# Selecting the conditioning weights on TensorE, and the first stage ordered by batch

## The diff under test

The subjects and a key come as one tile of 128 partitions, and the table lies in 128 partitions too. VectorE makes one one-hot tile; TensorE multiplies it with the table in 32 products of 32x32 weights into banks 0 to 3, and ScalarE and VectorE copy two banks each into `wrow`, for all groups. The bias is selected by four more products into bank 4. VectorE, not ScalarE, copies the transposed halves, which take turns in banks 5, 6 and 7. The condition of a group is issued batch by batch, with one transposed half of the group two before after batch 0 and the other after batch 2, and the router of the group three before after batch 1. Both halves of the router use bank 4. The store of conditioned rows goes ahead of the first expert loads for six groups, where it was four, and `sw2` is loaded behind x.

```diff
@@ -100,14 +107,10 @@
         tword = at("tword", [1, WORDS], I32)
 
         early = [base[0]]
-        tabr = at("tabr", [P, CH, E], F32, early)
-        hot = at("hot", [P, TILES, E], F32, early)
         wrow = at("wrow", [P, TILES, CH], F32, early)
-        prod = at("prod", [P, GT, CH, E], F32, early)
+        hot = at("hot", [P, QUADS, BATCH], F32, early)
         early[0] = base[0] + 4 * KC * SHARED * 4
-        front = at("front", [P, TILES + E], I32, early)
-        pick = at("pick", [E, BATCH + CH + 2], I32, early)
-        hot_out = at("hot_out", [E, BATCH], F32, early)
+        pick = at("pick", [P, S_COLS], I32, early)
         xtr_last = at("xtr_last", [P, GT, D], F32, early)
         bias = at("bias", [P, TILES], F32, early)
...
@@ -290,18 +293,17 @@
 
         ident = cst[:, C_ID:C_ID + P]
 
-        def picks(t0, t1):
-            shape = [P, t1 - t0, CH, E]
-            return (tabr[:, :, :].unsqueeze(1).broadcast_to(shape),
-                    hot[:, t0:t1, :].unsqueeze(2).broadcast_to(shape))
+        def picked_of(r):
+            return bank[r][:, 0:D].rearrange("p (d t) -> p t d", t=TILES)
+
+        def turned_in(i, c):
+            return bank[5 + (i * KC + c) % 3]
 
         block = ctx.enter_context(nc.Block())
 
 
         @block.sync
         def _(sp):
-            sp.dma_start(tabr[:, :, :].rearrange("p j e -> p (j e)"), table).then_inc(s("table_in"), 16)
-
             sp.dma_start(xres[:, 0:2, :], x_t[0][:, 0:2, :]).then_inc(x_first[0], 16)
             sp.dma_start(cst[:, 0:C_BLK], consts[:, 0:C_BLK]).then_inc(s("shapes_in"), 16)
             def load_x(g):
@@ -318,16 +320,16 @@
             for g in range(1, 5):
                 load_x(g)
             sp.dma_start(swst[:, :], sw13).then_inc(s("sw_in"), 16)
-            sp.dma_start(sw2st[:, :], sw2).then_inc(s("sw_in"), 16)
             for g in range(5, GROUPS):
                 load_x(g)
+            sp.dma_start(sw2st[:, :], sw2).then_inc(s("sw2_in"), 16)
             sp.dma_start(cst[:, C_BLK:C_COLS], consts[:, C_BLK:C_COLS]).then_inc(s("const_in"), 16)
             sp.dma_start(idi[:, :], adapters.partition_broadcast(P)).then_inc(s("ids_in"), 16)
-            for g in range(4):
+            for g in range(6):
                 keep(g)
             load_expert(0)
             load_expert(1)
-            for g in range(4, GROUPS):
+            for g in range(6, GROUPS):
                 keep(g)
             load_expert(2)
             load_expert(3)
...
@@ -380,15 +382,12 @@
             pool.wait_ge(s("c_prep"), 2)
             pool.memset(segm[:, :, 0:1], 0.0).then_inc(s("c_prep"), 1)
             pool.memset(gate4[:, :, :, :], 0.0).then_inc(s("gate_spread"), 1)
-            pool.wait_ge(s("pick_in"), 16)
-            pool.tensor_scalar(hot_out[:, :], pick[:, 0:BATCH], pick[:, BATCH + CH:BATCH + CH + 1].bitcast(F32),
-                              pick[:, BATCH + CH + 1:].bitcast(F32), ALU.is_equal, ALU.mult).then_inc(s("out_ready"), 1)
             pool.wait_ge(s("gate_in"), 32)
             pool.wait_ge(s("gate_spread"), 1)
             for m in range(HALF):
                 pool.tensor_copy(gate4[:, :, m, m * E:(m + 1) * E], gatew[:, :, :]).then_inc(s("gate_spread"), 1)
 
-            pool.wait_ge(s("sw_in"), 32)
+            pool.wait_ge(s("sw_in"), 16)
             for k in range(KC):
                 pool.tensor_copy(sw13h[:, k, :], swst[:, k * 2 * SHARED:(k + 1) * 2 * SHARED]).then_inc(s("sw_hi"), 1)
             def shared_x_hi(i):
@@ -397,6 +396,7 @@
                                  ).then_inc(s("xs_hi"), 1)
 
             shared_x_hi(0)
+            pool.wait_ge(s("sw2_in"), 16)
             pool.tensor_copy(sw2h[:, :, :].rearrange("p a b -> p (a b)"), sw2st[0:SC, :]).then_inc(s("sw_hi"), 1)
...
@@ -467,7 +467,6 @@
         def _(act):
 
 
-            act.dma_start(front[:, :], front_in).then_inc(s("front_in"), 16)
             act.dma_start(pick[:, :], pick_in).then_inc(s("pick_in"), 16)
             act.dma_start(xres[:, 2:GT, :], x_t[0][:, 2:GT, :]).then_inc(x_first[1], 16)
...
@@ -490,22 +489,19 @@
                 act.activation(x_hi_of(i).rearrange("p a b -> p (a b)"), xT_of(i)[:, :, :].rearrange("p a b -> p (a b)"),
                                ACT.Copy).then_inc(s("xs_hi"), 1)
 
-            def keep_xT(i):
-                for c in range(KC):
-                    act.wait_ge(s("T_done"), i * KC + c + 1)
-                    act.activation(xT_of(i)[:, c, :], bank[6 + c][:, :], ACT.Copy).then_inc(s("xtT_ready"), 1)
-
             def keep_raw(h):
                 act.wait_ge(s("raw_done"), h + 1)
-                act.activation(lraw[:, h, :], bank[4 + h][:, 0:P], ACT.Copy).then_inc(s("raw_kept"), 1)
-
-            act.wait_ge(s("bias_made"), 1)
-            act.activation(bias[:, :], bank[5][:, 0:TILES], ACT.Copy).then_inc(s("bias_ready"), 1)
-            conditioned(0)
-            for g in range(1, GROUPS):
+                act.activation(lraw[:, h, :], bank[4][:, h * P:(h + 1) * P], ACT.Copy).then_inc(s("raw_kept"), 1)
+
+            def weight_rows(r):
+                act.wait_ge(s("picked"), r + 1)
+                act.activation(wrow[:, :, r * E:(r + 1) * E], picked_of(r), ACT.Copy).then_inc(s("rows_ready"), 1)
+
+            weight_rows(0)
+            weight_rows(1)
+            for g in range(GROUPS):
                 conditioned(g)
-                keep_xT(g - 1)
-                if g == HALF + 1:
+                if g == HALF + 2:
                     keep_raw(0)
             def shared_silu(i, c, buffers=hidden_s):
...
@@ -542,7 +538,6 @@
             act.wait_ge(s("xt_ready"), TILES)
             act.wait_ge(s("bias_ready"), 2)
             routed_weight_hi(0)
-            keep_xT(GROUPS - 1)
             act.wait_ge(kept_early[1], 16)
             shared_silu(0, 0)
...
@@ -717,26 +712,20 @@
                 dve.wait_ge(s("c_link"), links[0])
 
 
-            dve.wait_ge(s("front_in"), 16)
-            def one_hot_rows(t0, t1):
-                shape = [P, t1 - t0, E]
-                dve.tensor_tensor(hot[:, t0:t1, :], front[:, t0:t1].unsqueeze(2).broadcast_to(shape),
-                                  front[:, TILES:].bitcast(F32).unsqueeze(1).broadcast_to(shape), ALU.is_equal
-                                  ).then_inc(s("hot_ready"), 1)
-
-            one_hot_rows(0, GT)
-
-            selected = [0]
-
-            def weigh_rows(t0, t1):
-                link(dve.tensor_tensor(prod[:, 0:t1 - t0], *picks(t0, t1), ALU.mult))
-
-            def add_rows(t0, t1):
-                dve.tensor_reduce(wrow[:, t0:t1, :].rearrange("p t j -> p (t j)"),
-                                  prod[:, 0:t1 - t0].rearrange("p t j e -> p (t j) e"), AX.X, ALU.add
-                                  ).then_inc(s("rows_ready"), 1)
-                selected[0] += 1
-                dve.wait_ge(s("rows_ready"), selected[0])
+            dve.wait_ge(s("pick_in"), 16)
+            shape = [P, QUADS, BATCH]
+            dve.tensor_tensor(hot[:, :, :], pick[:, S_IDS:S_IDS + BATCH].unsqueeze(1).broadcast_to(shape),
+                              pick[:, S_KEY:S_KEY + QUADS].bitcast(F32).unsqueeze(2).broadcast_to(shape), ALU.is_equal
+                              ).then_inc(s("hot_ready"), 1)
+
+            def weight_rows(r):
+                dve.wait_ge(s("picked"), r + 1)
+                dve.tensor_copy(wrow[:, :, r * E:(r + 1) * E], picked_of(r)).then_inc(s("rows_ready"), 1)
+
+            def keep_xT(i):
+                for c in range(KC):
+                    dve.wait_ge(s("T_done"), i * KC + c + 1)
+                    dve.tensor_copy(xT_of(i)[:, c, :], turned_in(i, c)[:, :]).then_inc(s("xtT_ready"), 1)
 
             def shared_x_lo(i):
                 dve.wait_ge(s("xs_hi"), i + 1)
@@ -747,12 +736,6 @@
                 dve.tensor_tensor(x_lo_of(i).rearrange("p a b -> p (a b)"), xT_of(i)[:, :, :].rearrange("p a b -> p (a b)"),
                                   x_hi_of(i).bitcast(F32).rearrange("p a b -> p (a b)"), ALU.subtract).then_inc(s("xs_split"), 1)
 
-            dve.wait_ge(s("table_in"), 16)
-            dve.wait_ge(s("hot_ready"), 1)
-            weigh_rows(0, GT)
-            add_rows(0, GT)
-            one_hot_rows(GT, TILES)
-            dve.wait_ge(s("hot_ready"), 2)
             def shared_weight_lo(k):
                 dve.wait_ge(s("sw_hi"), k + 1)
                 if k < KC:
@@ -763,12 +746,19 @@
                                       sw2h[:, :, :].bitcast(F32).rearrange("p a b -> p (a b)"), ALU.subtract
                                       ).then_inc(s("sw_split"), 1)
 
-            for i in range(1, GROUPS):
-                weigh_rows(i * GT, (i + 1) * GT)
-                add_rows(i * GT, (i + 1) * GT)
+            weight_rows(2)
+            weight_rows(3)
+            dve.wait_ge(s("bias_made"), 1)
+            dve.tensor_copy(bias[:, :], bank[4][:, 0:TILES]).then_inc(s("bias_ready"), 1)
+            for i in range(4):
+                keep_xT(i)
             shared_weight_lo(0)
```

(150 more changed lines are left out.)

## The program it belongs to

```python
w = weights[subjects]                      # (128, 32, 32)
cond = einsum('bct,bcd->bdt', x, w) + bias[subjects][:, :, None]
xt = cond.reshape(4096, 256)
scores = softmax(xt @ gate_w.T)            # 8 experts
top_w, top_idx = top_k(scores, 2)
y = sum_e dense_w[:, e] * ((silu(xt @ w1[e].T) * (xt @ w3[e].T)) @ w2[e].T)
z = (silu(xt @ sw1.T) * (xt @ sw3.T)) @ sw2.T
x = x + y + z
x = x + L1_ffn(L1_cond(x))
```

## Baseline

| what | value |
|---|---|
| time, median of 3 (lowest, highest) | 420.39 us (419.45, 420.82) |
| span of the profiled execution | 417.6 us |
| TensorE busy | 408.6 us (98%) |
| VectorE busy | 313.4 us (75%) |
| ScalarE busy | 248.9 us (60%) |
| GpSimd busy | 190.2 us (46%) |
| chain that ended last, share of the span | TensorE 83%, VectorE 9%, ScalarE 5% |

### Its profile

The page is one execution under the profiler, slowest core; times in us unless marked ns, Lnnn a source line. Parts: engine busy times, 40 slices in busy tenths (PEclk is TensorE's granted clock), DMA queues, the critical chain, the costliest instruction groups (busy, mean ns, idle before and its releaser), DMA issues.

```text
span 417.6 us, 8680 instructions
## 1 busy us (share of the span) xinstructions
PE 408.6 (98%) x2947; PEld 332.7 (80%) x2947; DVE 313.4 (75%) x733; ACT 248.9 (60%) x552; POOL 190.2 (46%) x194
## 2 busy tenths in 40 slices
PE   8999999999999999999999999999999999999996
PEld 5668788888899999999999998885665756657564
DVE  6997999997976766665666654859678786787855
ACT  3996566475356565556556554238467484674955
POOL 4410079701764454454445105637566575765110
PEclk9999999999999999999999999999999999999999
DMA  8999200000365655556565423312232232322102
GB/s 247 372 389 360 78 0 2 1 2 9 100 195 160 171 158 164 156 174 164 149 181 158 107 76 99 89 51 65 79 111 88 64 115 74 117 88 64 50 27 76
DMA packets 37290, 50.44 MB, mean 121 GB/s; under 512 B 4504, under 2 KB 30496, under 8 KB 37248
## 3 DMA queue, kind: packets, MB, share of 16 engines
q1 hardware_dynamic: 29904, 31.76, 22.6%
q0 software_dynamic: 6480, 17.70, 16.0%
q10 hardware_dynamic: 864, 0.43, 0.4%
HBM read 32.18 MB, written 17.69 MB: 119 GB/s over the span
## 4 chain that ended last, share of the span: by engine, by line
PE 83%; DVE 9%; ACT 5%; DMA 1%; issue 1%; ACTq 0%; DVEq 0%
PE bank L1181 17%; PE bank L1183 16%; PE bank L1182 16%; PE bank L1456 13%; PE bank L1471 6%; PE bank L1345 4%; PE bank L1384 2%; PE bank L1383 2%; PE bank L1365 2%; ACT xtr L482 2%; PE bank L1422 2%; ACT xtT L496 2%; DVE hsl L802 1%; DVE hsf L795 1%; DMA xres<-in_x 1%
## 5 line engine op out<-in xcount | busy, mean ns | idle before, releaser
L419 POOL DMA_INDIRECT xg<-kept,perm x71 | 68.5, 965 | 82.9 <-PE bank L1345 49.9
L1456 PE MATMUL bank<-h,wg 128*128 128x512 fp8e4 x256 | 61.9, 380 | 0.2 <-ACT ff L662 0.2
L426 POOL DMA_INDIRECT ga<-slots_out,slot x32 | 32.2, 1005 | 37.6 <-SPq L358 21.2
L1181 PE MATMUL bank<-w13h,xgl 128*128 x142 | 48.9, 344 | 0.1
L1003 DVE TENSOR_TENSOR hrl<-bank,hrh 128x256 fp32r<-128x256 f32 (+1 forms) x36 | 15.2, 421 | 44.2 <-ACT hrh L601 44.2
L1456 PEld LDWEIGHTS bank<-h,wg 128*128 128x128 fp8e4 x256 | 22.6, 98 | 31.5 <-ACT ff L662 12.5
L1183 PE MATMUL bank<-w13h,xgh 128*128 x142 | 45.5, 320 | 0.0
L1182 PE MATMUL bank<-w13l,xgh 128*128 x142 | 45.5, 320 | 0.0
L660 ACT ACTIVATE gel<-bank 128x512 bf16<-128x512 f32 x64 | 39.7, 620 | 6.7 <-PE bank L1456 3.5
L426 POOL DMA_INDIRECT gb<-slots_out,slot x32 | 37.9, 1184 | 9.8 <-issue 9.8
L408 POOL TENSOR_SCALAR places<-cst,placef 128x72 f16<-128x72 f32 x28 | 26.0, 948 | 33.0 <-DVE placef L890 33.0
(11 more groups left out here) (199 smaller groups left out, 1165.0 us busy)
## 6 DMA issues: line engine op xcount, KB each, us to landing
slots_out<-yr SPq DMA_DIRECT2D x35, 256.0 KB, 2.1
xres<-in_x SPq DMA_DIRECT2D x7, 512.0 KB, 8.9
kept<-xtr SPq DMA_DIRECT2D x7, 512.0 KB, 8.3
out_x<-fin SPq DMA_DIRECT2D x6, 512.0 KB, 2.8
w13raw<-in_rw SPq DMA_DIRECT2D x8, 352.0 KB, 5.8
w2raw<-in_rw SPq DMA_DIRECT2D x8, 256.0 KB, 6.5
wgst<-in_wgate SPq DMA_DIRECT2D x16, 128.0 KB
xg<-kept,perm POOLq DMA_INDIRECT x71
```

What stands on the lines that cost most here:

```text
L419: pool.indirect_dma_start(out=xg[i % GATHERS][:, j, :], out_offset=None, in_=kept, in_offset=bass.IndirectOffsetOnAxis(perm[:, 2 * i + j:2 ...
L426: pool.indirect_dma_start(out=buf[:, g % 2, j, :], out_offset=None, in_=slots_out, in_offset=bass.IndirectOffsetOnAxis(slot[:, k, g * GT + ...
L1181: pe.matmul(dst, al, bh, start=first, stop=False, skip_group_check=True)
L1456: ins = pe.matmul(bank[bk][:, :], wg8[:, kk, half, c * P:(c + 1) * P], h8[:, k, kk, :], start=(kk == 0), stop=(kk == KC - 1))
```

## Expected

TensorE alone was to set the first stage's pace: +4 us for the cut condition, less 1.5 gained, +0.6 for the start, sum +3.1, less about 1 for work done ahead; 422.3 us predicted, range 417 to 426.

## Measured

New time over old: 1.0565, so slower.

The changed kernel takes 443.76 us (median of 4, 442.64 to 444.68) against 420.24 for the kernel before (median of 4, the three runs above and one more): a ratio of 1.0565, 95% interval 1.0549 to 1.0582, so 5.6% slower. The profiled execution spans 441.8 us, where it was 417.6.

What follows compares the result with a forecast made beforehand.

Steps and rivals of the forecast that it cites:

- The side: Whole kernel: slower, 422.3 us predicted; chances 0.53 for slower, 0.14 for the same, 0.33 for faster.
- the lost overlap: First stage: the 16 condition products, side by side in 0.73 us, are cut by batch; alone, each part costs about 0.5.
- The strongest way to the other side: First stage: condition parts overlap with transposes and router, TensorE about 2.0 us per group, kernel 417.5; faster had chance 0.33.
- 3.1 us per group: First stage, TensorE: 0.6 for parts 3 and 0, twice 0.5, 0.9 for transposes, 0.57 for the router; 2.45 before.
- the term most short: First stage, each group: the eight transposes of both halves were taken at 0.9 us.
- +4 for the first: First stage: cutting the condition makes groups 3.1 against 2.45 us, +4 us over six groups, before 1.5 gained.
- 3.1 less about 1: Whole kernel: terms sum to +3.1 us; about 1 off for what ScalarE and VectorE have done ahead at stage end.
- start the first condition 0.6 us later: Kernel start: one-hot, 32 products and four copies put the first condition near 7.2 us, where it was 6.56.
- gain 1.5 us from relieved copies: First stage: TensorE's waits for ScalarE end, 0.15 x 7 = 1 us, plus 0.5 waited before the router at 28.13.
- 0.15 was predicted: First stage: TensorE waits some 0.15 us per group for ScalarE, which the relieved copies would remove.

## Looking back

### Why the prediction was wrong

**The main cause.** In the new order TensorE's work for a group is six pieces: single batches of the condition (four of its 16 small products each), with full-array work between them. In that order TensorE, once at 1.2 GHz, the lower of its two clock levels, stays there until the last single batch of the first stage is through. The kernel before with only this order changed took 450.9 us; the changed kernel with the condition of a group issued whole, and its two transposed halves together behind it, took 423.4 us, so the order carries 20.3 of the 23.5 us that were lost. The clock is on record in the trace of the changed kernel with the old number of warm-up products (products of ones that no one reads, 48 before and 22 in the change), which took 442.6 us: the same pieces take 0.56 to 0.59 us at a granted clock of 1.00 and 1.01 to 1.05 at 0.50. The clock is 0.50 there from 12.6 to 50 us; the last single batch starts at 44.47.

**The side and the lost overlap were right.** It was predicted that the pieces lose the overlap of the 16 products and that TensorE, not ScalarE or VectorE, sets the pace. Both hold. The strongest way to the other side, that the parts of the condition overlap with the work around them and a group falls to 2.0 us, did not come: each piece starts a full piece's length behind the one before. TensorE was predicted to need 3.1 us per group; at the high level the pieces measure 0.56 for a single batch, 0.59 for a pair of batches and for a transposed half and 0.57 for a router, so six make about 3.5, an estimate from those. That is 1.0 above the old 2.45, where 0.65 was predicted; the term most short is the transposes, two halves of 0.59 where 0.9 was taken for both.

**The step that failed is the clock.** The prediction took every duration from the steady part of the kernel before, where TensorE ran at its high level, and took that level for given in the new order. The measured group is 6.15 us: 1.0 of the extra 3.7 is the cutting, net of the waits that the change removed, the other 2.7 the level. Over six to seven groups that makes 6 to 7 and 16 to 19 us. The forecast had +4 for the first and nothing for the second, hence 422.3 for 443.8, and a range that ended at 426 (its own terms, 3.1 less about 1 on 420.39, add up to 422.5). A sign stood early in the trace of the kernel before:

```profile
10.38 1.97 PE L1204 MATMUL bank<-cst,xtr 128*128 128x128 f32 x8
```

Eight transposes take 1.97 here, and 1.09 at 15.76. So the engine was slow there and something in the stage made it fast; the question what the new order would do to that was not asked.

**The order decides the way back, not the fall.** With the old number of warm-up products the clock fell to 0.50 near 12 us in both orders, each time soon after a wait for x. With the condition whole the short times were back at 15.95; with it cut, at 50. In the kernel before with the new order the clock fell already between 7 and 8 us, before any condition was cut, and stayed at 0.50 until 62.

**A full busy line does not mean a high clock.** From 14 to 48 us of the changed kernel with the old number of warm-up products TensorE is busy 34.00 of 34.00 us, at a granted clock of 0.50. Its weight loads are busy 14.98 of these, and 14.85 in the same stretch of the changed kernel, where the kernel before has 8.09 of the 14.00 us from 14 to 28. In the changed kernel:

```profile
24.76 0.63 PEld L1208 LDWEIGHTS bank<-xtT,gate 128*32 128x32 f32 x16 [0.81 <-DVE xtT L728]
...
26.78 0.71 PEld L1195 LDWEIGHTS bank<-cst,xtr 128*128 128x128 f32 x4 [0.81 <-issue]
```

Both loads come after 0.81 us without one, while the products of a single batch run out. (The copy by VectorE that the first row names had ended at 22.5.) The Trainium skill, in "TensorEngine Tiling (Array Packing)", section Key Properties, states that changing the tiling mode drains the engine; these rows agree. The Trainium skill, in "TensorE: Matmul & The Clock Gate", section What's actually happening, has the clock go between 1.2 and 2.4 GHz by how busy the engine has been; the granted clocks of 0.50 and 1.00 agree with the two levels. The busy share of the profile does not tell the level here, as the 34.00 us at 0.50 show. Four full-array products ahead of each condition part and each transposed half did not raise the level (470.3 us). The condition issued whole with the two transposed halves kept apart by the router does reach the high level (423.9 us, 2.39 per group). The cause is therefore the cut condition, not the interleaving of the other pieces; whether its few busy row strips or its further changes of work weigh more was not parted.

**The rest of the change** was predicted to start the first condition 0.6 us later and to gain 1.5 us from relieved copies. The start came 1.26 later (7.82 for 6.56), as TensorE waited 1.4 for the one-hot and 0.6 for the copied weights. The relief is real: with the condition whole a group takes 2.26 us against 2.45, 0.19 less where 0.15 was predicted. But the high level then came at 18 us, not at 12. Putting the warm-up products back as well brought the first condition to 6.88 and the kernel from 423.4 to 422.1 us. The last 2.2 us (ratio 1.0053) are not settled. The scan that ends the ranking is 2.1 us later in that trace than in the kernel before, so they lie ahead of it. TensorE waits there 1.23 us for x up to 11.1, though this group's condition starts no later than in the kernel before (11.12 for 12.28), and 1.26 us at 24.2 for nothing that the profile names. Neither was tested, nor was the new order of stores and loads by itself.

### What to carry to other kernels

A predicted duration of TensorE holds only at the level at which its row was taken, so ask of a new order whether it will earn that level, above all where small tiled products are cut into groups that use a part of the array. Keep the products that can run side by side together in issue. At the high level cutting them made a group about 3.5 us (an estimate from the pieces) where 2.26 were measured with them together, and the low level added 2.7 more. At the low level one batch takes 1.01 us and all four together 1.09.

### What the runs showed of the hardware

- Order alone, with the same products, kept the granted clock at 0.50 from 8 to 62 us in the kernel before with the new order, and from 12.6 to 50 us in the changed kernel with the old number of warm-up products, though this warm-up had brought the short times ahead of the stage (33 products of ones, then a condition of 0.66 us). With the condition issued whole the second of these was back at the high level in 4 us.
- In the traces with the condition cut the level came back 4 to 10 us after the last single batch had started, never before: at about 50 us in the changed kernel (last batch started at 46.3), at 50 in it with the old number of warm-up products (44.5), at 76 in it with four more full-array products ahead of each condition part and transposed half (72.3) and at 62 in the kernel before with the new order (52.5).
- A clock line of all nines does not prove the high level. In the changed kernel it reads 1.00 throughout, while the router takes 1.01 us up to 48 us and 0.57 after 51, just as it does at recorded clocks of 0.50 and 1.00. The durations of an operation that appears in both stretches are the safer reading.
- Four full-array products ahead of each part of the cut condition and each transposed half, up to 0.54 us in every 1.55, did not lift the level while the condition was cut.
